# One gate instead of two in each four gathers of GpSimd, layers 1 and 3 of a graph network

## The chip, the cores and the metric

The kernel runs on one core of a Trainium2 chip. The metric is the device time of one execution in microseconds (us); lower is better. Engines are named as the profile names them: PE is TensorE's matrix multiplication, PEld its weight load, DVE VectorE, ACT ScalarE, POOL GpSimd, SP SyncE.

## What is computed

A graph of 6250 nodes and 106250 edges, sorted by destination, passes through four layers. Each normalizes the nodes' rows of 256 numbers and adds a message-passing result. Layers 1 and 3 are attention layers, here layer 1's core:

```python
z = jnp.einsum('nd,hdf->nhf', h, W)
es = jnp.einsum('nhf,hf->nh', z, a_src)
ed = jnp.einsum('nhf,hf->nh', z, a_dst)
e = jax.nn.leaky_relu(es[src] + ed[dst], SLOPE)
m = jax.ops.segment_max(e, dst, num_segments=N)
ex = jnp.exp(e - m[dst])
denom = jax.ops.segment_sum(ex, dst, num_segments=N)
alpha = ex / safe
out = jax.ops.segment_sum(alpha[:, :, None] * z[src], dst, num_segments=N)
```

Layer 1 has 4 heads, layer 3 has 8 and a self-loop at every node. Layer 0 is an equivariant convolution with weights that a small network computes for every edge, layer 2 a weighted sum over the edges. All four gather rows of a table by the edges' sources.

## The kernel before, in words

The edges are cut into 880 steps of up to 128 edges, each step within one tile of 128 destination nodes. A step's sum over its edges is one product on TensorE: a 0/1 matrix (`one`, which edge goes to which node) with the gathered rows (`G`), into a bank of PSUM (`pM`), from which DVE adds it to the node tile's running sum (`acc`).

Layers 1 and 3 are both `edge_attention` (L225). It goes through the steps in 28 chunks of C = 32 (the last has 16), and everything in a chunk goes by fours, C4 = 8 of them. `G` holds two chunks. In iteration a the engines do two things at once: they prepare chunk a (`mark` makes the 0/1 matrices, `turn` and `pick` bring each edge's destination score) and they finish chunk b = a - 1 (`scores`, the maxima, `weigh` multiplies the gathered rows by the attention weights, `scatter` at L548 is the product on TensorE, `add` at L423 the running sum on DVE). TensorE may be R = 3 steps ahead of DVE, since there are three banks. It counts each finished product up on the semaphore `s_m`; DVE waits for it before each sum, and TensorE waits for `s_acc`, DVE's count, before it reuses a bank.

POOL issues the gathers, one indirect transfer of 128 rows a step (L290, from `table` by the indices `ib`). A four q of chunk a may be overwritten when the same four of chunk a - 2 is summed up, so POOL first waits for `s_m` (L283). An instruction of POOL's own, a product of one number by itself into `gate` (L285), carries that wait and counts `s_i` up. A second gate of the same kind stands ahead of the third gather of each four (L286 to L290):

```python
for j in range(4 * q, 4 * q + 4):
    if j % 4 == 2:
        v = 4 * C4 + w
        pool.tensor_tensor(gate[0:1, v:v + 1], ..., ALU.mult).then_inc(s_i, 1)
    pool.indirect_dma_start(G[:, par * C + j, 0:ROW], None, tab, ...)
```

ScalarE writes the next chunk's indices into the half of `ib` that chunk a - 1 used (`fetch_next`, L515), once `s_i` says that the gates of chunk a - 1 are over. DVE waits for the gathers themselves (`s_g`) at the start of `scores`.

The other layers are written in other functions. Layer 2 (`edge_sum`, L591, with `gather_rows`, L181) has a gate (L192) and then four gathers (L193), TensorE's product at L655, DVE's sum at L635, four banks. Layer 0 gathers at L1323 without gates, each gather behind a wait for ScalarE, with TensorE's product at L1447 and DVE's sum at L1408. The layers run one after the other: 0, 1, 2, 3.

The order on each engine is written out by hand, and the chunks are unrolled, so the order of instructions on an engine is that of the code.

Of the kernel before, what the change touches and what calls it, by code (L numbers as in the profile page):

```python
# [17 lines left out]
P = 128  # L18
# [18 lines left out]
def build(nc, a, out):  # L37
# [4 lines left out]
    F32, I32, BF16 = mybir.dt.float32, mybir.dt.int32, mybir.dt.bfloat16  # L42
    ALU = mybir.AluOpType
# [66 lines left out]
    with top:  # L110
# [39 lines left out]
        def freed(eng, sem, value):  # L150

            if not (type(value) is int and value <= 0):
                eng.wait_ge(sem, value)
# [71 lines left out]
        def edge_attention(H, tab, acc, W, node_sc, slope, zero_to, loops):  # L225


            C, C4, R, NB = 32, 8, 3, 2
# [4 lines left out]
            with Stage() as se:  # L233
                G = se.sb("G", [P, 2 * C, W])
                one = se.sb("one", [P, 2 * C, P])
                oneT = [se.sb(f"oneT{j}", [P, 4, P]) for j in range(NB)]
                ib, gate = se.sb("ib", [P, 2 * C], I32), se.sb("gate", [1, 6 * C4])
                thr = se.sb("thr", [P, 3, KP + 1])
                relj = se.sb("relj", [P, NC])
                brk = [se.sb(f"brk{j}", [P, V + 1]) for j in range(2)]  # L240
# [16 lines left out]
                s_R, s_f, s_bt, s_al, s_msg, s_m, s_acc, s_rs, s_v, s_z, s_rows, s_i = (  # L257
                    se.sem(n) for n in ("s_R", "s_f", "s_bt", "s_al", "s_msg", "s_m", "s_acc", "s_rs", "s_v", "s_z", "s_rows", "s_i"))
# [5 lines left out]
                def over_chunks(eng, do):  # L264

                    for a_ in range(NC + 1):
                        do(a_, a_ % 2, C if a_ < NC - 1 else TAIL if a_ < NC else 0, 0 if a_ == 0 else TAIL if a_ == NC else C)
# [5 lines left out]
                with nc.Block() as block:  # L273
                    @block.gpsimd
                    def _(pool):
                        pool.memset(gate[:, :], 1.0).then_inc(s_i, 1)
                        pool.wait_ge(s_i, 1)

                        def gather(a_, par, n_a, n_b):
                            for q in range(n_a // 4):  # L280
                                if q == 0:
                                    pool.wait_ge(s_ib, a_ + 1)
                                freed(pool, s_m, C * a_ - 2 * C + 4 * q + 4)  # L283
                                w = par * C4 + q
                                pool.tensor_tensor(gate[0:1, w:w + 1], gate[0:1, 3 * C4:3 * C4 + 1], gate[0:1, 3 * C4:3 * C4 + 1], ALU.mult).then_inc(s_i, 1)  # L285
                                for j in range(4 * q, 4 * q + 4):  # L286
                                    if j % 4 == 2:
                                        v = 4 * C4 + w
                                        pool.tensor_tensor(gate[0:1, v:v + 1], gate[0:1, 3 * C4:3 * C4 + 1], gate[0:1, 3 * C4:3 * C4 + 1], ALU.mult).then_inc(s_i, 1)
                                    pool.indirect_dma_start(G[:, par * C + j, 0:ROW], None, tab,  # L290
                                                            bass.IndirectOffsetOnAxis(ap=ib[:, par * C + j:par * C + j + 1], axis=0)
                                                            ).then_inc(s_g[par * C4 + q], 16)
                        over_chunks(pool, gather)
# [166 lines left out]
                    @block.scalar  # L460
                    def _(act):
                        def fetch(c, par):
                            nc.scalar.activation(ib[:, par * C:(par + 1) * C], srcI[:, ds(C * c, C)], ACT.Copy).then_inc(s_ib, 1)

                        def turned(a_, par, q):
                            x = C4 * a_ + q
                            act.wait_ge(s_tt, x + 1)
                            freed(act, s_d, x - NB + 1)
                            nc.scalar.activation(oneT_of(a_, par, q)[:, :, :], pT[q % 2][:, :, :], ACT.Copy).then_inc(s_tc, 1)  # L469

                        def oneT_of(a_, par, q):
                            return oneT[q % 2]

                        def chunk(a_, par, n_a, n_b):
                            b_, mq = a_ - 1, n_a // 4
                            if n_b:
                                if loops:
                                    act.wait_ge(s_xs, b_ + 1)
                                    for g in range(GR):
                                        ins = nc.scalar.activation(self_s[:, g * P:(g + 1) * P].rearrange("p (h k) -> p k h", h=4)[:, 0:n_b, :],  # L480
                                                                   pD[:, 0:n_b, 4 * g:4 * g + 4], ACT.Copy)
                                    ins.then_inc(s_ds, 1)
                                act.wait_ge(s_t, b_ + 1)
                                ins = nc.scalar.activation(gK[:, :], pX[:, 0:V], ACT.Copy)
                                if loops:
                                    ins = nc.scalar.activation(dK[:, :], pX[:, V:2 * V], ACT.Copy, scale=2.0)
                                ins.then_inc(s_kc, 1)
                                if n_a:
                                    fetch_next(a_, par)
                            else:  # L490
                                fetch(0, 0)
                                fetch(1, 1)
                            for q in range(min(3, mq)):
                                turned(a_, par, q)
                            if n_b:
                                act.wait_ge(s_dr, b_ + 1)
                                nc.scalar.activation(r[:, :], dr[:, :], ACT.Exp).then_inc(s_er, 1)
                                act.wait_ge(s_df, (2 * b_ + 1) if loops else b_ + 1)
                                nc.scalar.activation(e[:, :], e[:, :], ACT.Exp).then_inc(s_ex, 1)
                                if loops:  # L500
                                    act.wait_ge(s_df, 2 * b_ + 2)
                                    nc.scalar.activation(dK[:, :], dK[:, :], ACT.Exp).then_inc(s_ex, 1)
                                act.wait_ge(s_bt, b_ + 1)
                                for g in range(GR):
                                    for w in range(2 if loops else 1):
                                        ins = nc.scalar.activation(G[:, (1 - par) * C:(1 - par) * C + n_b, D + w * H + 4 * g:D + w * H + 4 * g + 4],
                                                                   pX[:, w * V + g * P:w * V + (g + 1) * P].rearrange("p (h k) -> p k h", h=4)[:, 0:n_b, :],
                                                                   ACT.Copy)
                                ins.then_inc(s_al, 1)
                            for q in range(3, mq):  # L510
                                turned(a_, par, q)

                        def fetch_next(a_, par):
                            if not (type(a_) is int and a_ + 1 >= NC):
                                act.wait_ge(s_i, 2 * C4 * a_ + 1)  # L515
                                fetch(a_ + 1, 1 - par)
                        over_chunks(act, chunk)

# [352 lines left out]
        with Stage() as st0:  # L871
# [405 lines left out]
            with Stage() as st:  # L1277
                acc = st.sb("acc0", [P, NT, 2 * D])
                with Stage() as se:
# [12 lines left out]
                    s_w, s_z, s_c, s_i, s_y, s_v, s_p = (se.sem(n) for n in ("s_w", "s_z", "s_c", "s_i", "s_y", "s_v", "s_p"))  # L1292
# [244 lines left out]
        with Stage() as s12:  # L1537
            acc = s12.sb("acc1", [P, NT, D + H1])
            x_sb = acc[:, :, 0:D]
            with Stage() as st1:  # L1540
                F1 = D // H1
                sc_d = st1.sb("sc_d", [P, NT, H1])
                with Stage() as st:
# [32 lines left out]
                    def dve_end(dve, n, j, pO, row, aux, s_ae, b):  # L1576
# [3 lines left out]
                    node_stage(1, x_in, rstd, shift, [D, 2 * H1], lambda w, b: [], [0, 0], act_end, dve_end,  # L1580
                               [(lambda n: table[1][ds(n * P, P), :], lambda row, aux: row[:, :])], ready={0: wz, 1: wa}, RW=D + H1)
                edge_attention(H1, table[1], acc, D + H1, sc_d, 0.01, -1000.0, False)
                with Stage() as st:
                    CH = NT // 5
# [73 lines left out]
        with Stage() as st3:  # L1658
            acc = st3.sb("acc3", [P, NT, D + 2 * H3])
            edge_attention(H3, table[3], acc, D + 2 * H3, score3, 0.2, None, True)  # L1660
            x_sb = st3.sb("x_sb", [P, NT, D])
            rsg, brow = st3.sb("rsg", [P, D]), st3.sb("brow", [P, D])
# [12 lines left out]
            with Stage() as st:  # L1675
# [4 lines left out]
                v = [st.sb(f"v{j}", [P, D]) for j in range(4)]  # L1680
# [246 lines left out]
```

## Time and profile before

| what | value |
|---|---|
| three runs | 7538.39, 7539.2, 7542.97 us, median 7539.2 |
| profiled execution | 7536.15 us, span 7534.4 us, mean granted TensorE clock 0.774 |
| PE busy | 5222.4 us (69%) |
| DVE busy | 4750.9 us (63%) |
| POOL busy | 3667.3 us (49%), 4676 instructions |
| ACT busy | 2098.0 us (28%) |
| GpSimd's transfers (queue q0) | 474.81 MB, 22.3% of the 16 engines' span |

Busy time is a sum over all layers. A group of instructions is given as its count, its busy time, the mean duration of one in ns, and the time that its engine sat idle just before such an instruction, with what ended most of that idle time. A releaser is inferred from semaphore events and can be only the last of several. In a timeline a row is one or more instructions in a row, with the start, the time they took and the idle time before them in brackets. Ends of TensorE's products are modelled.

### The profile page before, as it was taken

How to read it: one execution, taken by the hardware profiler on the slowest of the kernel's cores; microseconds unless marked ns; L12 is line 12 of the kernel's file. 1: busy time of each engine (PE TensorE's matmuls, PEld its weight loads, DVE VectorE, ACT ScalarE, POOL GpSimd, SP SyncE). 2: the span in 40 equal slices, each digit the busy share in tenths (PEclk: the TensorE clock that was granted, in tenths of full speed). 3: DMA queues.
4: the chain of work that ended last, by engine and by line, in shares of the span. 5: the costliest groups of instructions: out<-in, count | busy, mean ns of one | idle time of the engine just before them, and what ended most of it. 6: DMA issues, size and time to landing. Idle time of an engine off the chain costs nothing. (4 is left out here: it accounts for less than half of the span.)

```text
span 7534.4 us, 82186 instructions
## 1 busy us (share of the span) xinstructions
PE 5222.4 (69%) x19641; PEld 3525.6 (47%) x19641; DVE 4750.9 (63%) x10529; ACT 2098.0 (28%) x5877; POOL 3667.3 (49%) x4676
## 2 busy tenths in 40 slices
PE   3899999995576766677555555547366666666567
PEld 3544444444455555555333333324355555555356
DVE  6799999995255555556644444455366666666765
ACT  3688888882211000001200000002011111111233
POOL 2355555550355655555076766650555555555010
PEclk9899999998666666766766776669566766667788
DMA  5322222223322222222233333321322222222201
GB/s 181 95 85 85 85 85 84 86 85 108 92 76 80 82 80 78 79 81 72 72 94 90 92 92 91 91 75 57 96 76 77 77 76 78 78 80 78 63 18 35
DMA packets 332444, 618.62 MB, mean 82 GB/s; under 512 B 94778, under 2 KB 207704, under 8 KB 331630
## 3 DMA queue, kind: packets, MB, share of 16 engines
q0 software_dynamic: 171200, 474.81, 22.3%
q1 hardware_dynamic: 153656, 132.87, 5.7%
q10 hardware_dynamic: 7200, 6.56, 0.3%
q8 instruction: 147, 2.41, 0.1%
q14 instruction: 241, 1.97, 0.1%
HBM read 553.62 MB, written 67.57 MB: 82 GB/s over the span
## 5 line engine op out<-in xcount | busy, mean ns | idle before, releaser
L290 POOL DMA_INDIRECT G<-table,ib x1760 | 1699.9, 966 | 425.8 <-issue 425.7
L548 PE MATMUL pM<-G,one 128*128 128x260 f32 (+1 forms) x3520 | 1300.4, 510 | 718.0 <-issue 415.8
L423 DVE TENSOR_TENSOR acc<-acc,pM 128x260 f32 (+1 forms) x1760 | 758.4, 431 | 1098.2 <-PE pM L548 458.7
L548 PEld LDWEIGHTS pM<-G,one 128*128 128x128 f32 x3520 | 781.5, 246 | 1073.6 <-issue 531.9
L1323 POOL DMA_INDIRECT G<-table,srcI x880 | 830.9, 944 | 754.1 <-ACT zt L1347 591.2
L655 PE MATMUL pM<-G,one 128*128 128x256 f32 x1760 | 676.4, 524 | 559.1 <-DVE one L628 391.6
L193 POOL DMA_INDIRECT G<-table,ib x880 | 841.3, 956 | 234.9 <-issue 234.9
L1447 PE MATMUL pM<-zt,one 128*128 128x512 f32 x1760 | 935.0, 612 | 3.1 <-DVE zt L1395 2.1
L1347 ACT ACTIVATE zt<-G,a4S 128x128 f32<-128x128 f32 x2640 | 856.7, 389 | 0.0
L469 ACT ACTIVATE oneT<-pT 128x512 f32<-128x512 f32 x440 | 261.3, 597 | 1976.7 <-PE pT L534 1094.6
L655 PEld LDWEIGHTS pM<-G,one 128*128 128x128 f32 x1760 | 393.1, 250 | 834.5 <-DVE one L628 546.2
L635 DVE TENSOR_TENSOR acc<-acc,pM 128x256 f32 x880 | 370.2, 421 | 480.9 <-PE pM L655 321.0
L1408 DVE TENSOR_TENSOR acc<-acc,pM 128x512 f32 x880 | 597.1, 679 | 71.6 <-issue 60.3
L413 DVE TENSOR_TENSOR G<-G,pX 128x512 f32<-128x512 f32 (+1 forms) x660 | 543.8, 858 | 44.1 <-issue 44.1
L285 POOL TENSOR_TENSOR gate<-gate 1x1 f32<-1x1 f32 x440 | 82.0, 186 | 975.9 <-PE pM L548 895.4
L1438 PEld LDWEIGHTS pE<-w2s,hid 100*128 100x128 f32 x1760 | 336.3, 191 | 424.6 <-issue 423.5
L1438 PE MATMUL pE<-w2s,hid 100*128 100x256 f32 x1760 | 527.7, 381 | 0.0
L534 PE MATMUL pT<-ident,one 128*128 128x128 f32 x1760 | 379.8, 363 | 101.7 <-issue 70.5
L1344 ACT ACTIVATE zt<-G,a4S 128x256 f32<-128x256 f32 x880 | 437.5, 497 | 0.0
L1447 PEld LDWEIGHTS pM<-zt,one 128*128 128x128 f32 x1760 | 306.0, 189 | 241.9 <-issue 171.1
L1389 DVE TENSOR_TENSOR zt<-pE,zt 128x768 f32<-128x768 f32 x440 | 417.9, 950 | 0.0
L540 PEld LDWEIGHTS pD<-sc_d,oneT 128*128 128x128 f32 x1760 | 330.1, 271 | 148.3 <-issue 135.0
(320 smaller groups left out, 6915.6 us busy)
## 6 DMA issues: line engine op xcount, KB each, us to landing
G<-table,ib POOLq DMA_INDIRECT x2640
far<-step_rec SPq DMA_DIRECT2D x224, 64.0 KB
G<-table,srcI POOLq DMA_INDIRECT x880
table<-row SPq DMA_DIRECT2D x100, 128.0 KB
table<-row SPq DMA_DIRECT2D x50, 132.0 KB
table<-row SPq DMA_DIRECT2D x50, 130.0 KB
base<-aux SPq DMA_DIRECT2D x50, 128.0 KB
bs<-base SPq DMA_DIRECT2D x50, 128.0 KB
```

What stands on the lines that cost most here:

```text
L193: pool.indirect_dma_start(G[j][:, :], None, rows, bass.IndirectOffsetOnAxis(ap=ib[:, j:j + 1], axis=0)).then_inc(s_g[j], 16)
L290: pool.indirect_dma_start(G[:, par * C + j, 0:ROW], None, tab, bass.IndirectOffsetOnAxis(ap=ib[:, par * C + j:par * C + j + 1], axis=0)).t ...
L413: ins = nc.vector.tensor_tensor(z, z, w.unsqueeze(3).broadcast_to([P, 4, 4, F]), ALU.mult)
L423: nc.vector.tensor_tensor(to, to, pM[j % R][:, :], ALU.add).then_inc(s_acc, 1)
L548: nc.tensor.matmul(pM[j % R][:, :], one[:, par * C + j, :], G[:, par * C + j, :], start=True, stop=True).then_inc(s_m, 1)
L655: nc.tensor.matmul(pM[j % R][:, :], one[j % R][:, :], G[j][:, :], start=True, stop=True).then_inc(s_m, 1)
L1323: pool.indirect_dma_start(G[:, k % GS, :], None, table[0], bass.IndirectOffsetOnAxis(ap=srcI[:, k:k + 1], axis=0)).then_inc(s_g[k % GS], 16)
L1344: nc.scalar.activation(zt[:, zi:zi + 4, :], g, ACT.Copy, scale=a4S[:, 0, k:k + 1])
L1347: ins = nc.scalar.activation(zt[:, to, :], g[:, 0:m + 2:m + 1, :], ACT.Copy, scale=a4S[:, 1 + m, k:k + 1])
L1408: nc.vector.tensor_tensor(to, to, pM[k % 2][:, :], ALU.add).then_inc(s_acc, 1)
L1438: nc.tensor.matmul(pE[q % 2][:, s, :, :], hid[q % 2][:, s, :], w2s[:, :], start=True, stop=True).then_inc(s_e, 1)
L1447: nc.tensor.matmul(pM[k % 2][:, :], one[q % 2][:, s, :], z_of(q)[:, s, :, :], start=True, stop=True).then_inc(s_m, 1)
```

## The change

The second gate of each four is left out. Its numbers in `gate` go, so the buffer gets smaller. `s_i` is counted up once for each four instead of twice, and the count that ScalarE waits for is adapted.

```diff
-                ib, gate = se.sb("ib", [P, 2 * C], I32), se.sb("gate", [1, 6 * C4])
+                ib, gate = se.sb("ib", [P, 2 * C], I32), se.sb("gate", [1, 4 * C4])
...
                                 for j in range(4 * q, 4 * q + 4):
-                                    if j % 4 == 2:
-                                        v = 4 * C4 + w
-                                        pool.tensor_tensor(gate[0:1, v:v + 1], gate[0:1, 3 * C4:3 * C4 + 1], gate[0:1, 3 * C4:3 * C4 + 1], ALU.mult).then_inc(s_i, 1)
                                     pool.indirect_dma_start(G[:, par * C + j, 0:ROW], None, tab,
...
                             if not (type(a_) is int and a_ + 1 >= NC):
-                                act.wait_ge(s_i, 2 * C4 * a_ + 1)
+                                act.wait_ge(s_i, C4 * a_ + 1)
                                 fetch(a_ + 1, 1 - par)
```

POOL's order at the start of layer 1, before (L285 and L289 are the two gates, L290 the gathers):

```order
L276 MEMSET gate 1x48
L285 TENSOR_TENSOR gate<-gate 1x1
L290 DMA G<-table,ib 128x260 x2
L289 TENSOR_TENSOR gate<-gate 1x1
L290 DMA G<-table,ib 128x260 x2
L285 TENSOR_TENSOR gate<-gate 1x1
L290 DMA G<-table,ib 128x260 x2
```

The same place in the changed kernel, whose lines below L286 stand three lines higher:

```order
L276 MEMSET gate 1x32
L285 TENSOR_TENSOR gate<-gate 1x1
L287 DMA G<-table,ib 128x260 x4
L285 TENSOR_TENSOR gate<-gate 1x1
L287 DMA G<-table,ib 128x260 x4
```

Nothing has moved; the four gathers of a four follow each other.

## Rows read from the trace of the kernel before

**Rows 1.** Page: groups; count, busy us, mean ns, idle us before them and releaser.

```profile
L290 POOL DMA_INDIRECT G<-table,ib x1760 | 1699.9, 966 | 425.8 <-issue 425.7
...
L423 DVE TENSOR_TENSOR acc<-acc,pM 128x260 f32 (+1 forms) x1760 | 758.4, 431 | 1098.2 <-PE pM L548 458.7
...
L1408 DVE TENSOR_TENSOR acc<-acc,pM 128x512 f32 x880 | 597.1, 679 | 71.6 <-issue 60.3
```

**Rows 2.** Line L285: duration of one, then idle us before it and times, by releaser.

```profile
L285 POOL TENSOR_TENSOR gate<-gate x440: 182/183/459, 1968.7 to 6962.9; 1x1 f32<-1x1 f32 x147
...
  PE pM L548: 895.4, 117
  DMA G<-table,ib: 42.5, 22
  DMA G<-table,srcI: 30.3, 15
```

**Rows 3.** Timeline of POOL, layer 1: start, us, instruction, idle before.

```profile
2606.58 0.18 POOL L285 TENSOR_TENSOR gate<-gate 1x1 f32<-1x1 f32 x1 [13.48 <-PE pM L548]
...
2621.41 0.95 POOL L290 DMA_INDIRECT G<-table,ib  x1 [0.30 <-issue]
2624.34 0.18 POOL L285 TENSOR_TENSOR gate<-gate 1x1 f32<-1x1 f32 x1 [1.98 <-DMA G<-table,srcI]
...
2663.33 0.18 POOL L285 TENSOR_TENSOR gate<-gate 1x1 f32<-1x1 f32 x1 [11.28 <-PE pM L548]
```

**Rows 4.** Timeline of PE and DVE in the same run of gathers, layer 1.

```profile
2613.72 1.48 PE L548 MATMUL pM<-G,one 128*128 128x260 f32 x6
2619.91 1.17 PE L548 MATMUL pM<-G,one 128*128 128x260 f32 x2 [4.71 <-issue]
...
2608.05 0.42 DVE L423 TENSOR_TENSOR acc<-acc,pM 128x260 f32 x1
...
2611.42 0.42 DVE L423 TENSOR_TENSOR acc<-acc,pM 128x260 f32 x1
...
2619.43 0.43 DVE L423 TENSOR_TENSOR acc<-acc,pM 128x260 f32 x1 [4.55 <-DMA G<-table,srcI]
2621.57 0.42 DVE L423 TENSOR_TENSOR acc<-acc,pM 128x260 f32 x1 [1.72 <-issue]
2624.36 0.43 DVE L423 TENSOR_TENSOR acc<-acc,pM 128x260 f32 x1 [2.37 <-DMA G<-table,srcI]
```

**Rows 5.** Groups of POOL, whole span: the gates that are left out.

```profile
L289 POOL TENSOR_TENSOR gate<-gate 1x1 f32<-1x1 f32 x440 | 83.5, 190 | 7.6 <-issue 0.3
```

**Rows 6.** Timeline of POOL, layer 1, one four of gathers and the next gate.

```profile
2641.70 0.18 POOL L285 TENSOR_TENSOR gate<-gate 1x1 f32<-1x1 f32 x1 [1.89 <-PE pM L548]
...
2643.32 0.95 POOL L290 DMA_INDIRECT G<-table,ib  x1 [0.30 <-issue]
...
2646.86 0.18 POOL L285 TENSOR_TENSOR gate<-gate 1x1 f32<-1x1 f32 x1
```

**Rows 7.** Timeline of POOL, layer 2, one four of gathers and the next gate.

```profile
4008.93 0.18 POOL L192 TENSOR_TENSOR gate<-gate 1x1 f32<-1x1 f32 x1 [2.89 <-ACT ib L169]
...
4014.01 0.18 POOL L192 TENSOR_TENSOR gate<-gate 1x1 f32<-1x1 f32 x1
```

**Rows 8.** Timeline of PE and DVE, layer 2, in a long run of gathers.

```profile
4043.15 0.70 PE L655 MATMUL pM<-G,one 128*128 128x256 f32 x2
...
4042.41 0.42 DVE L635 TENSOR_TENSOR acc<-acc,pM 128x256 f32 x1 [1.00 <-PE pM L655]
...
4045.24 0.42 DVE L635 TENSOR_TENSOR acc<-acc,pM 128x256 f32 x1 [2.15 <-PE pM L655]
...
4048.07 0.42 DVE L635 TENSOR_TENSOR acc<-acc,pM 128x256 f32 x1 [2.15 <-PE pM L655]
...
4051.60 0.42 DVE L635 TENSOR_TENSOR acc<-acc,pM 128x256 f32 x1 [2.85 <-PE pM L655]
```

**Rows 9.** Timeline of POOL, layer 0: a gather after one of the longer waits.

```profile
703.71 0.95 POOL L1323 DMA_INDIRECT G<-table,srcI  x1 [1.63 <-ACT zt L1347]
```

## The prediction, made before the changed kernel ran

> **What bounds the kernel now.** I read three things in this order: the groups of the profile's page, POOL's own waits at its gates, and the timeline of one stretch of layer 1, of layer 2 and of layer 0. The page's groups say where the changed code stands [rows 1]: the 1760 gathers of layers 1 and 3 keep POOL 1699.9 us busy, while the running sums on DVE (L423) sit idle for 1098.2 us, most of it put down to TensorE. Neither engine is full, so these layers are bounded by a chain of signals and not by one engine's work.
>
> POOL's waits [rows 2] show who holds whom. POOL waits at the gate of L285 for TensorE 895.4 us in all, and 37 more waits of about 2 us (42.5 and 30.3 us) are put down to transfers. So POOL has time to spare: a gate costs 183 ns, and an operation left out on POOL mostly lengthens a wait. There are 440 gates at L285, eight in a chunk of 32 gathers, so 55 chunks. 117 + 22 + 15 = 154 waits, of which one in each chunk is the long one of 11 to 14 us at the chunk's turn. That leaves 99 short waits, about two in a chunk.
>
> What such a short wait ends is seen in one run of gathers in layer 1 [rows 3]: POOL goes from 2606.58 without a break through 12 gathers, the last at 2621.41, and gets its next gate only at 2624.34. In the same run TensorE and DVE begin well and then stop [rows 4]. From 2608.05 to 2611.42, four sums take 3.37 us, 0.84 us each. TensorE's next three steps (six passes from 2613.72) are over by 2615.20 by the modelled ends, yet DVE starts the sum of the first of them at 2619.43 after 4.55 us idle, and the next two at 2621.57 and 2624.36. TensorE itself then waits 4.71 us for the sum to free a bank. The results were there; the signal that they were there came late, and all of it at once when POOL paused. The row's releaser, a transfer, is only the last event before the sum; the sum waits for TensorE's count.
>
> So in layers 1 and 3 the late signals in long runs of gathers set the pace: three sums in 10.6 us from 2613.72 to 2624.36, where the free pace is 0.84 us a sum.
>
> **The change, part by part.**
>
> *The gate at L289 goes, 440 times* [rows 5]. Its busy time is 83.5 us, but POOL doesn't gain that. With the gate, four gathers take from gate to gate 2646.86 - 2641.70 = 5.16 us [rows 6]. Without it the next gather starts 0.30 us after the one before, as inside each pair. Layer 2 has just that order, one gate and four gathers, and takes 4014.01 - 4008.93 = 5.08 us [rows 7]. So each gate left out gives POOL 0.08 us, 35 us in all. Of that, the last run of each chunk is followed by the long wait, which swallows it. What can count is the 99 runs of 12 gathers that end in a short wait: three of these gates each, 99 x 3 x 0.08 = **24 us less**, if the next run begins as soon after the last gather as now.
>
> *The order of the gathers.* Four gathers now follow each other without another operation between them. What that does to TensorE's signals no row of layers 1 and 3 shows, so I bound it from both sides by the two nearest stretches. In layer 2, where POOL already issues in that order, the sums in a long run start at 4042.41, 4045.24, 4048.07 and 4051.60, 3.06 us apart on average, with TensorE's steps over long before (the one of 4043.15 by 4043.85, and DVE's next sum only at 4045.24) [rows 8]. In layer 1, with a gate before each pair, the three late sums are 2.14 and 2.79 us apart, 2.47 on average [rows 4]. If layers 1 and 3 take on layer 2's spacing, each run's two late intervals grow by 0.6 us, 1.2 us a run and 119 us in 99 runs. That is the upper end. The lower end is nothing: layer 2 differs in other things too (four banks instead of three, no picking in between), and the spacing may come from those. A gain by the spacing I leave out as an end of its own: denser gathers have no row that shows fewer late signals, and layer 0, whose gathers are broken by waits like that of 1.63 us [rows 9], has sums that sit idle for 71.6 us in 880 [rows 1]: the more room between the gathers, the less lateness.
>
> Between 0 and 119 us I take half, **60 us more**. The row nearest to the new order is layer 2's, which speaks for the whole; but a run ends with POOL's pause in any case, which lets all signals through at once and cuts the last interval short, and that speaks for less.
>
> *The wait of ScalarE at L515* now asks for 8 x a + 1 instead of 16 x a + 1 counts: both say that the gates of chunk a - 1 are over. Behind that wait stand ScalarE's next indices and its copies for TensorE, so a longer one would hurt, but the chunk's gathers are issued while the chunk before is summed, an iteration earlier. The long wait of 11 to 14 us that POOL has behind it covers it. If that cover went, the price would be POOL's own lateness. I cost it at nothing. *The gate's buffer* shrinks from 48 to 32 words; its fill at the start is two operations in all: nothing.
>
> *The sum*: -24 + 60 = +36 us. The profiled execution took 7536.15 us, which gives 7572. The median of the three runs is 3.05 us above it, so I forecast **7575 us**.
>
> A rule stands against this. The row shows sums that start 4.55 us after DVE was free while gathers run [rows 4]. The Trainium skill, "SBUF — State Buffer", section "Who interferes with whom", states that a DMA never contends with a compute engine. By that rule the gathers' spacing could not touch TensorE's signals, and only the 24 us would be left; here the rows leave it open, since what is late is a signal and not an access to SBUF.
>
> **Rivals.**
>
> 1. *The pace of POOL decides, and the signals stay as they are: faster.* The late signals come through when POOL pauses, and POOL pauses when its released gathers are issued. Then a run of 12 gathers that is 3 x 0.08 us shorter brings the next one forward by as much, and the 24 us are kept: 7515 us. For it: the run, the pause of about 2 us and the next run follow each other regularly [rows 2, 3]. Against it: layer 2's wider spacing. It decides if the late sums stay about 2.5 us apart. The rule above would give the same time.
>
> 2. *The wait takes all of it: no change.* POOL's 895.4 us of waits grow by 35 us and nothing else moves: 7539 us. For it: the third run of each chunk is hidden that way already. Against it: the next run's start depends on the last gather, about twice a chunk.
>
> 3. *Layer 2's spacing comes in full: much slower.* 119 - 24 = +95 us, 7634 us. It is the far end of the forecast's own case.
>
> That the change might not do what it says is excluded: the order of POOL's instructions shows 440 fewer gates and the same gathers, and the other engines' orders stay as they were.
>
> **How the numbers follow.** About 0.2%, 15 us, is what a measurement of this kernel can tell from no change, so below 7524 counts as faster and above 7554 as slower. Slower by late signals, from a quarter to all of the 119 us, has 0.50. Rival 1 has 0.30; rival 2, with the cases in which the two terms cancel, 0.20. Cases of both signs hold most of the chance, so the forecast's own range is 7554 to 7634. The whole range goes from rival 1 with all 440 gates counted (7539 - 35 = 7504, rounded to 7505) to the full spacing, 7634.
>
> **What would show it.** Right: in layers 1 and 3 the group of gathers keeps its count and its 0.97 us; from gate to gate four gathers take 5.08 us; DVE's idle time before L423 grows above 1098.2 us by some 60 us; the late sums in a run stand nearer to 3 us apart; layers 0 and 2 keep their times. Wrong: the sums' idle time falls or stays, and the runs of 12 gathers follow each other 0.24 us sooner (rival 1); POOL's waits at L285 grow by about 35 us and the stages keep their length (rival 2). The whole account is wrong if the runs break up otherwise, say into 8 or 16 gathers, for then a run's pause, not its spacing, has changed, or if time moves in layer 0 or 2, whose code is the same.

## The result, and the profile after

The changed kernel took 7563.4 us (median of 20 runs) beside 7541.6 us of the kernel before on the same chip (20 runs): ratio 1.0028, 95% interval 1.0021 to 1.0035. It is slower by some 22 us. The prediction said 7575 us, slower.

In the changed kernel every line below the edit stands three lower: L290 is now L287, L423 is L420, L548 is L545, L1408 is L1405. First the page: the span, and the groups that answer to [rows 1] (count, busy us, mean ns, idle us before them and releaser).

```profile
span 7560.0 us, 81746 instructions
...
L287 POOL DMA_INDIRECT G<-table,ib x1760 | 1684.3, 957 | 491.0 <-issue 491.0
...
L420 DVE TENSOR_TENSOR acc<-acc,pM 128x260 f32 (+1 forms) x1760 | 758.4, 431 | 1116.9 <-PE pM L545 455.2
...
L1405 DVE TENSOR_TENSOR acc<-acc,pM 128x512 f32 x880 | 597.1, 679 | 71.6 <-issue 56.8
```

The sums of layers 1 and 3 sit idle for 18.7 us more (1098.2 to 1116.9), not 60, and 11.6 of these stand in layer 1 (557.1 to 568.7). Layer 0's group is as it was, to the tenth. The waits of POOL at its gate L285, over the whole span (us, times), answer to [rows 2]:

```profile
L285 POOL TENSOR_TENSOR gate<-gate x440: 182/183/461, 1971.0 to 6986.8; 1x1 f32<-1x1 f32 x147
...
  PE pM L545: 958.3, 130
  DMA G<-table,srcI: 36.3, 17
  DMA G<-table,ib: 28.8, 14
```

POOL waits 62.9 us longer for TensorE, and in 130 pieces instead of 117. Where, the same view tells by layer. The kernel before, its waits for TensorE in layer 1 and in layer 3:

```profile
  PE pM L548: 409.6, 62
...
  PE pM L548: 485.8, 55
```

The changed kernel, layers 1 and 3:

```profile
  PE pM L545: 419.0, 62
...
  PE pM L545: 539.3, 68
```

Layer 3 has 53.5 of the 62.9 us. The length of the layers shows the same. The 880 sums of layer 3 in the kernel before, with their first and last start:

```profile
L423 DVE TENSOR_TENSOR acc<-acc,pM x880: 427/438/440, 5406.8 to 7048.8; 128x272 f32 x176
```

and in the changed kernel:

```profile
L420 DVE TENSOR_TENSOR acc<-acc,pM x880: 427/438/440, 5411.9 to 7074.8; 128x272 f32 x176
```

That is 1642.0 us before and 1662.9 us after, 20.9 us more of the 25.6 us by which the spans differ. Layer 1 takes 1541.9 us before (2087.3 to 3629.2) and 1541.4 us after (2089.5 to 3630.9). Layer 2, whose code is the same, takes 1270.0 and 1275.4 us, which is within its scatter: the other seven traces from chips like this one (below) give 1269.2 to 1274.4 us.

What DVE waits for in layer 3 says more than the sum over both layers. The kernel before, its sums and the first operation of the maxima, which waits for ScalarE's copy of TensorE's transposed scores:

```profile
L423 DVE TENSOR_TENSOR acc<-acc,pM 128x272 f32 x880 | 384.7, 437 | 541.1 <-DMA G<-table,ib 244.8 <-PE pM L548 203.4 <-DVE acc L423 52.1
...
L346 DVE SCALAR_TENSOR_TENSOR e<-gK 128x256 f32<-128x256 f32 x28 | 11.9, 426 | 12.0 <-ACT dK L486 7.0 <-issue 5.0
```

The changed kernel:

```profile
L420 DVE TENSOR_TENSOR acc<-acc,pM 128x272 f32 x880 | 384.7, 437 | 548.2 <-PE pM L545 233.7 <-DMA G<-table,ib 214.9 <-DVE acc L420 53.9
...
L343 DVE SCALAR_TENSOR_TENSOR e<-gK 128x256 f32<-128x256 f32 x28 | 11.9, 426 | 21.8 <-ACT dK L483 18.8 <-issue 3.0
```

So of the 20.9 us that layer 3 is longer, 7.1 stand before the sums and 9.8 before the maxima.

How a chunk can break up, the timeline of POOL shows in one of layer 3 of the changed kernel (start, us, instruction, idle before).

```profile
5602.23 0.18 POOL L285 TENSOR_TENSOR gate<-gate 1x1 f32<-1x1 f32 x1 [15.98 <-PE pM L545]
...
5607.62 0.18 POOL L285 TENSOR_TENSOR gate<-gate 1x1 f32<-1x1 f32 x1
...
5612.71 0.18 POOL L285 TENSOR_TENSOR gate<-gate 1x1 f32<-1x1 f32 x1
...
5620.45 0.18 POOL L285 TENSOR_TENSOR gate<-gate 1x1 f32<-1x1 f32 x1 [2.67 <-PE pM L545]
...
5626.15 0.18 POOL L285 TENSOR_TENSOR gate<-gate 1x1 f32<-1x1 f32 x1 [0.64 <-PE pM L545]
...
5645.54 0.95 POOL L287 DMA_INDIRECT G<-table,ib  x1 [0.30 <-issue]
5669.44 0.18 POOL L285 TENSOR_TENSOR gate<-gate 1x1 f32<-1x1 f32 x1 [22.95 <-PE pM L545]
```

Four gathers take 5612.71 - 5607.62 = 5.09 us from gate to gate, where [rows 6] had 5.16: the gain of 0.08 us is there. The run of 12 gathers from 5602.23 is followed by one of only 4 (5620.45 to 5626.15), a pause of 0.64 us, and one of 16 up to 5646.5. This chunk lasts 67.2 us (5602.23 to 5669.44), where the 27 steps from chunk to chunk in this layer take 61.3 us on average, (7046.5 - 5392.0) / 27 by DVE's first operation of each. It is an example and not the rule: counted over layer 3, a run ending where over 0.5 us lie between two gathers, the kernel before has 45 runs of 12, 22 of 8, 13 of 4 and 3 of 16, the changed one 43, 24, 19 and 2.

### The profile page after: what moved, and what is told of

It is laid out like the page before. It is cut to its first block and busy times, and to the rows that moved or that the text cites. A ratio compares the mean times of both kernels' runs of the same rounds, so it can differ in the third digit from the quotient of the medians.

```text
span 7560.0 us, 81746 instructions
## 1 busy us (share of the span) xinstructions
PE 5220.7 (69%) x19641; PEld 3535.3 (47%) x19641; DVE 4752.9 (63%) x10529; ACT 2097.9 (28%) x5877; POOL 3570.4 (47%) x4236
## 5 line engine op out<-in xcount | busy, mean ns | idle before, releaser
L287 POOL DMA_INDIRECT G<-table,ib x1760 | 1684.3, 957 | 491.0 <-issue 491.0
L545 PE MATMUL pM<-G,one 128*128 128x260 f32 (+1 forms) x3520 | 1296.4, 510 | 735.2 <-issue 344.2
L420 DVE TENSOR_TENSOR acc<-acc,pM 128x260 f32 (+1 forms) x1760 | 758.4, 431 | 1116.9 <-PE pM L545 455.2
L545 PEld LDWEIGHTS pM<-G,one 128*128 128x128 f32 x3520 | 794.9, 248 | 1080.3 <-issue 451.2
L652 PEld LDWEIGHTS pM<-G,one 128*128 128x128 f32 x1760 | 384.9, 246 | 841.3 <-DVE one L625 544.8
L1405 DVE TENSOR_TENSOR acc<-acc,pM 128x512 f32 x880 | 597.1, 679 | 71.6 <-issue 56.8
L285 POOL TENSOR_TENSOR gate<-gate 1x1 f32<-1x1 f32 x440 | 82.2, 187 | 1030.5 <-PE pM L545 958.3
```

Source lines behind the costliest of these rows:

```text
L420: nc.vector.tensor_tensor(to, to, pM[j % R][:, :], ALU.add).then_inc(s_acc, 1)
L545: nc.tensor.matmul(pM[j % R][:, :], one[:, par * C + j, :], G[:, par * C + j, :], start=True, stop=True).then_inc(s_m, 1)
L652: nc.tensor.matmul(pM[j % R][:, :], one[j % R][:, :], G[j][:, :], start=True, stop=True).then_inc(s_m, 1)
L1405: nc.vector.tensor_tensor(to, to, pM[k % 2][:, :], ALU.add).then_inc(s_acc, 1)
```

## Experiments

All kernels are the changed one with the number of small operations set ahead of each gather. GP lists how many stand ahead of each of a row of four (or eight) gathers; each has its own element of the gate's buffer and its own count. After the first diff only the lines that say what is different are shown; the buffer's elements and ScalarE's count, which follow from GP, are not shown again. H is 4 in layer 1. The first four were run together on one chip, the next four on another, three on a third and the last on a fourth.

### Which layer: the first two, and the same again

```diff
+            GP = (1, 0, 0, 0) if H == 4 else (1, 0, 1, 0)
+            GN = sum(GP)
-                ib, gate = se.sb("ib", [P, 2 * C], I32), se.sb("gate", [1, 4 * C4])
+                ib, gate = se.sb("ib", [P, 2 * C], I32), se.sb("gate", [1, 2 * GN * C4 + 1])
-                                pool.tensor_tensor(gate[0:1, w:w + 1], gate[0:1, 3 * C4:3 * C4 + 1], gate[0:1, 3 * C4:3 * C4 + 1], ALU.mult).then_inc(s_i, 1)
                                 for j in range(4 * q, 4 * q + 4):
+                                    for i in range(GP[j % 4]):
+                                        pool.tensor_tensor(gate[0:1, w:w + 1], gate[0:1, 2 * GN * C4:2 * GN * C4 + 1], gate[0:1, 2 * GN * C4:2 * GN * C4 + 1], ALU.mult).then_inc(s_i, 1)
+                                        w += 2 * C4
-                                act.wait_ge(s_i, C4 * a_ + 1)
+                                act.wait_ge(s_i, GN * C4 * a_ + 1)
```

> The second small operation is left out in layer 1 alone, and stands in layer 3 as in the kernel before. Theory 'crowding' (without the operation TensorE's signals come later in the runs of gathers, and the trace of the changed kernel shows the loss in layer 3 alone: first to last sum 1642.0 to 1662.8 us, layer 1 1541.9 to 1541.4): same as the kernel before, about 7541 us, within 4 us. Rival 'two equal halves' (each layer costs the same per gate, and one profiled run misled): about 7552 us. Rival 'GpSimd's pace' (the operations left out save 0.08 us each on the path): about 12 us below before, 7530 us.

Measured: ratio 1.0066 (1.0048 to 1.0083), 7678.4 us beside 7627.9 us. None of the three.

```diff
-            GP = (1, 0, 0, 0) if H == 4 else (1, 0, 1, 0)
+            GP = (1, 0, 1, 0) if H == 4 else (1, 0, 0, 0)
```

> The second small operation is left out in layer 3 alone, and stands in layer 1 as before. Theory 'crowding' as the trace of the changed kernel splits it: all of the loss, about 7563 us. Rival 'two equal halves': about 7552 us. Rival 'GpSimd's pace': about 7530 us; then the loss would have come from layer 1 or from the layer between.

Measured: ratio 1.0049 (1.0032 to 1.0065), the way that the theory had it (7563 us is a ratio of 1.0028), but more. But on this chip the kernel before itself took 7627.9 us, 1.1% more than on the first, and I had also made the gate's buffer 17 or 33 words wide instead of 48, so that the buffers behind it moved. So I took the kernel before and the changed kernel to another chip, and made the first two again with the buffer's old width.

Next the kernel before, without an edit.

> The kernel before, unchanged, for a trace from the chip on which the next three run. On the chip of the first four experiments its median was 7628 us, 1.1% over the 7541.6 us of the first chip. Theory 'a chip's own lateness': layers 0 as on the first chip (sums end near 1722 us), and the difference stands in layers 1 to 3. Rival: it is spread over all stages in proportion.

Measured: 7538.2 us in its one run; the kernel before took 7544.5 us here (median of 17). This was a chip like the first, so the question could be asked only the other way round, from the first four traces: layer 0's last sum starts there at 1721.2 to 1724.7 us (1721.7 before, 1725.5 here), and layer 2 takes 1283.0 to 1285.7 us (1272.8 here). So what the slower chip adds stands behind layer 0, as the first theory said. What it is stays open: DVE's sums take 431 ns on both, and the gathers of one and the same kernel, the first experiment's, 960 ns on the slower chip and 961 on a faster one, so it is waiting and not work.

The changed kernel, without an edit.

> The changed kernel, unchanged. If the small operation's effect is the same on another chip: ratio 1.0028 to the kernel before. If layers 1 and 3 each lose what the first two experiments lost on their chip (0.66% and 0.49%) and the losses add: ratio 1.011. If the loss depends on how the two layers' patterns fall: anything between.

Measured: ratio 1.0044 (1.0026 to 1.0061), and in layer 3 1671.6 us. The loss is there again.

```diff
-            GP = (1, 0, 0, 0) if H == 4 else (1, 0, 1, 0)
+            GP = (1, 0, 0, 0, 1, 0, 0, 0) if H == 4 else (1, 0, 1, 0, 1, 0, 1, 0)
-                ib, gate = se.sb("ib", [P, 2 * C], I32), se.sb("gate", [1, 2 * GN * C4 + 1])
+                ib, gate = se.sb("ib", [P, 2 * C], I32), se.sb("gate", [1, 48])
```

> The second small operation left out in layer 1 alone, as in the first experiment, but with the gate buffer 48 elements wide in both layers as in the kernel before, so that no other buffer moves. Theory 'the operation itself': as in the first experiment, ratio 1.005 to 1.008. Rival 'the first experiment's loss came from buffers that moved by 60 bytes': ratio within 0.002 of 1.

Measured: ratio 1.0003 (0.9991 to 1.0014). By this expectation the moved buffers had been to blame in the first experiment; the chip was a third possibility that I had not named, so the first kernel was run once more below.

```diff
-            GP = (1, 0, 0, 0, 1, 0, 0, 0) if H == 4 else (1, 0, 1, 0, 1, 0, 1, 0)
+            GP = (1, 0, 1, 0, 1, 0, 1, 0) if H == 4 else (1, 0, 0, 0, 1, 0, 0, 0)
```

> The second small operation left out in layer 3 alone, the gate buffer 48 elements wide in both layers as in the kernel before. The kernel with it left out in layer 1 alone came out at a ratio of 1.0003 (0.9991 to 1.0014) and the changed kernel at 1.0028 and 1.0044. Theory 'layer 3 alone loses': ratio 1.0025 to 1.0045. Rival 'the two together, or the smaller gate buffer': ratio within 0.0015 of 1.

Measured: ratio 1.0034 (1.0021 to 1.0046). With the buffer as before, leaving the operation out in layer 3 alone costs all that the change costs.

The first experiment's kernel, without an edit.

> The first experiment's kernel again, gate buffers of 17 and 33 elements, on another chip. Theory 'the chip' (its 1.0066 came from that chip, on which the kernel before took 7628 us): ratio within 0.002 of 1 here, as with the buffer of 48 elements (1.0003), if the kernel before takes about 7540 us. Rival 'the buffers that moved by 60 bytes': ratio 1.005 to 1.008 again.

Measured: ratio 1.0009 (0.9999 to 1.0019), the kernel before at 7546.1 us. So it was the chip and not the buffers: on the slower chip layer 1 loses as well (1610.3 us with one operation, 1553.0 to 1575.4 us with two or more in the other three kernels there), on the other three chips it doesn't. This kernel now has a trace from either kind of chip, which answers the question above the direct way: layer 0 takes 1422.9 us on the slower and 1421.9 here, layer 1 1610.3 and 1547.6, layer 2 1285.7 and 1269.3, layer 3 1691.5 and 1654.9.

The layers' lengths (first to last start of the sums) and POOL's waits for TensorE at the gates, from the traces of the faster chips:

| kernel | layer 1 | wait, times | layer 3 | wait, times |
|---|---|---|---|---|
| before, two operations in both | 1541.9 | 409.6, 62 | 1642.0 | 485.8, 55 |
| before again | 1533.5 | 392.2, 57 | 1648.6 | 508.0, 66 |
| left out in layer 1 alone | 1532.3 | 407.4, 62 | 1644.0 | 483.9, 54 |
| left out in layer 1 alone, again | 1547.6 | 433.9, 69 | 1654.9 | 508.8, 57 |
| left out in layer 3 alone | 1547.0 | 403.6, 59 | 1655.8 | 527.1, 64 |
| changed | 1541.4 | 419.0, 62 | 1662.9 | 539.3, 68 |
| changed again | 1543.6 | 426.0, 66 | 1671.6 | 558.3, 75 |

One trace scatters by 10 to 15 us, and the one taken again is of a longer execution than most (7566 us, median 7552). The groups of layer 3 stand apart all the same, if barely in length: 1642.0 to 1654.9 us with two operations and 1655.8 to 1671.6 us with one, 16 us more on average, and POOL waits 483.9 to 508.8 us for TensorE with two and 527.1 to 558.3 us with one, 45 us more. In layer 1 the wait grows by 19.8 us, and the length stays (1540.8 and 1541.2 us on average).

220 operations left out give POOL 17.6 us in a layer, by 0.08 each. What POOL doesn't work in a layer, it waits. With the waits put down to transfers counted too, POOL's waits at the gates grow by 19.1 us in layer 1, about the gain, and by 35.5 us in layer 3, about the gain and the 16 us by which the layer is longer. So the growth of POOL's wait follows from the layer's length and doesn't explain it.

Where the 16 us stand, DVE's waits in layer 3 show in part. Before the sums they are 541.1, 538.4, 542.0 and 542.6 us with two operations and 544.8, 548.2 and 539.4 with one, 3 us more on average. Before the maxima they are 12.0, 19.1, 11.8 and 20.6 us with two and 19.9, 21.8 and 41.6 with one, 12 us more on average, though the two groups touch. So most of the loss is not at the sums.

### Place or time, and one operation more

```diff
+            GP = (2, 0, 0, 0)
```

> Both small operations stand ahead of the four gathers, none ahead of the third. GpSimd has as many instructions as in the kernel before. Theory 'crowding by time' (what counts is GpSimd's time for four gathers, wherever the operation stands): as the kernel before, about 7541 us. Rival 'place' (what counts is that no more than two gathers stand back to back): as the changed kernel, about 7563 us, or some us above it.

Measured: ratio 0.9971 (0.9955 to 0.9987), on the slower chip, where the two expectations are ratios of 1.000 and 1.003. Both operations ahead of four uninterrupted gathers are a little better than one ahead of each pair. The rival 'place' falls: four gathers in a row do no harm if the pause ahead of them is longer. Why it is even a little better was not tested.

```diff
+            GP = (1, 1, 1, 1)
```

> A small operation ahead of each of the four gathers, in layers 1 and 3: two more per four than in the kernel before, three more than in the changed one. Theory 'crowding': each further operation gives what the first one gave, 22 us for 440 of them, so about 44 us below the kernel before, 7498 us; at the least below 7535 us. Rival 'GpSimd's pace' (each operation costs 0.08 us on the path of 99 runs of 12 gathers, 6 more per run): about 48 us above the kernel before, 7590 us.

Measured: ratio 0.9996 (0.9982 to 1.0010). Neither: the operations give nothing more, and they cost nothing on the path either, so both the straight line of the one and the pace of the other are wrong. The timeline of POOL in that kernel shows why so little changes:

```profile
2403.82 0.18 POOL L289 TENSOR_TENSOR gate<-gate 1x1 f32<-1x1 f32 x1
2404.15 0.98 POOL L291 DMA_INDIRECT G<-table,ib  x1 [0.15 <-issue]
2405.15 0.18 POOL L289 TENSOR_TENSOR gate<-gate 1x1 f32<-1x1 f32 x1
2405.48 0.98 POOL L291 DMA_INDIRECT G<-table,ib  x1 [0.15 <-issue]
```

From the end of one gather (2405.13) to the next (2405.48) are 0.35 us, where two gathers without an operation between them stand 0.30 us apart. A single operation goes into room that is there anyway.

### A real pause

```diff
+            GP = (10, 0, 0, 0, 1, 0, 0, 0)
-                ib, gate = se.sb("ib", [P, 2 * C], I32), se.sb("gate", [1, 48])
+                ib, gate = se.sb("ib", [P, 2 * C], I32), se.sb("gate", [1, 96])
```

> Ahead of every second four gathers of layers 1 and 3 ten small operations stand in place of one, some 2 us of GpSimd's time, none ahead of the third gather. In the traces TensorE's signals come late from 7 to 8 us into a run of back-to-back gathers, and a pause of 2 us ends it. Theory 'crowding, ended by a pause': runs of 8 gathers last 10.2 us, late sums of layers 1 and 3 fall to less than half of their some 120, and the time to below the kernel before by 100 to 250 us (ratio 0.967 to 0.987). Rival 'small operations are no pause': late signals stay, and GpSimd's 1.8 us for every eight gathers lie partly on the path: ratio 1.00 to 1.03.

Measured: ratio 0.9768 (0.9745 to 0.9790), 7371.8 us beside 7544.5 us. Operations that do nothing but take time make the kernel faster by 173 us. The timeline of POOL shows the pause that they make, 5535.42 to 5537.07, 1.65 us:

```profile
5534.47 0.95 POOL L290 DMA_INDIRECT G<-table,ib  x1 [0.30 <-issue]
5535.44 1.48 POOL L289 TENSOR_TENSOR gate<-gate 1x1 f32<-1x1 f32 x10
5537.07 0.98 POOL L290 DMA_INDIRECT G<-table,ib  x1 [0.15 <-issue]
```

and the waits at the gates of layer 3 show what it does for POOL, where the table has 54 to 75 pieces:

```profile
L289 POOL TENSOR_TENSOR gate<-gate x1127: 182/183/618, 5289.9 to 6780.6; 1x1 f32<-1x1 f32 x188
...
  PE pM L548: 304.3, 24
```

There is one wait a chunk left, the long one; the 32 gathers of a chunk go through without a stop. Call a sum late that starts 2 us or more after both its step's modelled end and DVE's operation before. Counted over all rows of the traces, layers 1 and 3 had 119 late sums of 463 us in all in the kernel before (106 and 435 us in its second trace), 121 and 505 us in the changed kernel (111 and 484 us), and here 61 and 181 us: half, and not less than half, of the number, but much less of the time. DVE's idle time before the sums falls from 1091.4 us in the kernel before on this chip to 970.0, and the granted clock between the first and the last sums is nearly the same (0.69 and 0.70 there in layers 1 and 3, 0.70 and 0.71 here), so it isn't the clock.

The 181.5 us between this span and that of the kernel before on the same chip (7536.4 and 7354.9) are 17.1 us in layer 1 and 55.1 us in layer 3, and about 55 us at the start of each: layer 1's first sum starts at 2090.7 us there and at 2035.4 us here. I had not looked at that start. First TensorE in the kernel before, in the trace of the rows above, where that sum starts at 2087.3 us:

```profile
1994.35 1.86 PE L540 MATMUL pD<-sc_d,oneT 128*128 x8 [5.14 <-issue]
1996.07 1.09 PE L534 MATMUL pT<-ident,one 128*128 128x128 f32 x4
2036.42 1.86 PE L540 MATMUL pD<-sc_d,oneT 128*128 x8 [39.26 <-issue]
...
2038.15 1.09 PE L534 MATMUL pT<-ident,one 128*128 128x128 f32 x4
```

ScalarE in the same stretch, which copies those transposes, four at a time:

```profile
2035.69 0.60 ACT L469 ACTIVATE oneT<-pT 128x512 f32<-128x512 f32 x1 [41.48 <-DMA a_pad<-zf]
2058.82 0.60 ACT L469 ACTIVATE oneT<-pT 128x512 f32<-128x512 f32 x1 [22.54 <-DMA a_pad<-zf]
```

the last of POOL's gathers there:

```profile
2051.29 0.94 POOL L290 DMA_INDIRECT G<-table,ib  x1 [0.43 <-issue]
```

and TensorE in the kernel with the pauses:

```profile
1997.00 1.09 PE L534 MATMUL pT<-ident,one 128*128 128x128 f32 x4
1998.87 1.86 PE L540 MATMUL pD<-sc_d,oneT 128*128 x8 [0.77 <-ACT oneT L469]
2000.59 1.09 PE L534 MATMUL pT<-ident,one 128*128 128x128 f32 x4
2002.46 1.87 PE L540 MATMUL pD<-sc_d,oneT 128*128 x8 [0.77 <-issue]
```

The transposes of 1996.07 are over at 1997.16, and their copy begins at 2035.69, 38.5 us later. Before that copy ScalarE waits for two counts, that of the transposes and that of the products of an earlier turn, both TensorE's, so the transfer that the row names is not what it waited for. The trace also keeps the times at which semaphores were counted up, and the transposes' count came at 2035.66: the reader wasn't slow, the count itself came late. In the other direction nothing is late: the copy is over at 2036.29, and TensorE goes on at 2036.42.

All that time POOL issues the 64 gathers of the first two chunks, which wait for nobody. With a pause after every eighth the same chain runs at 3.6 us a turn in these rows. So a signal can be late not by some 4 us, as the runs of 12 had suggested, but by tens of us. How long does not follow from the gathers' end alone: this one came 16.5 us before POOL was done with its last gather (2052.23), and the next, for the transposes that are over at 2039.24, let the copy begin at 2058.82, 6.6 us after that.

```diff
-            GP = (10, 0, 0, 0, 1, 0, 0, 0)
+            GP = (5, 0, 0, 0, 5, 0, 0, 0)
```

> Five small operations ahead of every four gathers, where the kernel with ten and one ahead of every eight (ratio 0.977) had 11 for eight: nearly the same time of GpSimd, cut into pauses of some 0.9 us after 5.1 us of gathers, where that kernel's were 1.63 us after 10.2 us. Theory 'time in all' (the share of time without gathers counts): as that kernel, ratio 0.972 to 0.982. Rival 'length of one pause' (a short pause leaves TensorE's signals late): ratio 0.99 to 1.01, over 90 late sums of more than 2 us in layers 1 and 3, and the first sum of layer 1 as late after its memset as in the kernel before (116 us, against 64 us with ten).

Measured: ratio 0.9897 (0.9881 to 0.9912), between the two. The trace says why: the two gains part. The starts are as with ten (layer 1's first sum 72.2 us after the first gate, 66.0 us with ten, 118.6 us before), so pauses of 0.93 us after four gathers are enough there. In the layers' length nothing is gained: 1546.2 and 1652.4 us, within the table's scatter, though late sums are 103 of 304 us only. The lateness isn't smaller there, it comes in smaller pieces: with sums counted from 0.3 us of lateness on, this kernel has 691 of 843 us and the kernel before 367 of 737 us, and DVE's idle time before the sums is 1101.8 us, where it was 1098.2.

```diff
-                        act.wait_ge(s_gt, (k + ahead - u + 8) // 4)
+                        act.wait_ge(s_gt, (k - j) // 8 * 11 + [-1, 0, 10, 11][j // 4] + 1)
-                    h = j // 4
-                    pool.tensor_tensor(gate[0:1, h:h + 1], gate[0:1, 4:5], gate[0:1, 4:5], ALU.mult).then_inc(s_gt, 1)
+                    for h in (range(0, 10), range(10, 11), range(11, 21), range(21, 22))[j // 4]:
+                        pool.tensor_tensor(gate[0:1, h:h + 1], gate[0:1, 22:23], gate[0:1, 22:23], ALU.mult).then_inc(s_gt, 1)
```

> The kernel with ten small operations and one ahead of every eight gathers in layers 1 and 3 (ratio 0.9768), and the same now in layer 2, where one stood ahead of each four. There a run of 16 gathers lasts 20.3 us and the pause after it 2.7 to 3.4 us; GpSimd waits only some 152 us in the whole layer, and nine further operations for 110 groups of eight take about 147 us by the 1.33 us that nine of them added. Theory 'crowding': late sums fall in layer 2 as well, and the time by 20 to 60 us below that kernel, ratio 0.969 to 0.975. Rival 'GpSimd becomes the bound of layer 2': its gathers and pauses then take 1264 us of the layer's 1271 us in one piece, and whatever it still waits for comes on top: ratio 0.977 to 0.990.

Measured: ratio 0.9854 (0.9833 to 0.9874), 7510.4 us beside 7623.7 us. This was again a slower chip, on which the kernel without layer 2's pauses wasn't run, so the ratio doesn't say what they cost. The group of layer 2's gates says whether POOL has become the bound:

```profile
L192 POOL TENSOR_TENSOR gate<-gate 1x1 f32<-1x1 f32 x1210 | 187.5, 186 | 19.1 <-ACT ib L169 14.5 <-issue 0.7
```

It has, in layer 2: 19.1 us of waiting are left of 151.6 in the kernel before, and the layer takes 1284.4 us, what it took on the other slower chip without them (1283.0 to 1285.7). So the pauses there take up POOL's room, and no gain is seen, although layer 2's late sums by the same count fall to 36 of 80 us, from 127 of 334 in the kernel before. Fewer late sums don't shorten a layer that something else bounds. That the ratio fell where the rival had it is no proof, since layers 1 and 3 are longer on such a chip too (1569.8 and 1671.4 us). Of the kernels run the fastest beside the kernel before is the one with pauses in layers 1 and 3 alone, at 0.9768.

## Why the prediction came out as it did

**What bounds the layers.** That TensorE's signals come late while POOL issues gathers back to back is right: a pause alone takes 2.3% off the kernel. But most of that, some 110 of 181.5 us, stands at the start of the two layers, in the first two chunks, which I had missed; a row with 39.26 us of idle TensorE stood in the trace. In the chunks behind, which I had read from one run of 12 gathers, the long pause gives 72 us, and the short one, which cuts the lateness up without making it less, gives nothing. How much of these chunks' time the late signals cost in all is not shown. One reading was wrong too: the late signals do not come "all at once when POOL paused". Two of the three late sums [rows 4] start at 2619.43 and 2621.57, while POOL issues until 2622.36.

**The gates left out on POOL.** 0.08 us each, as forecast: 5.09 us from gate to gate. The step behind it failed: of the 24 us that were to reach the path nothing did. The runs got shorter and POOL's waits longer, in layer 1 by about as much as POOL gained. There rival 2 describes what happened.

**The order of the gathers, 60 us.** This step failed, in its size and in its mechanism. The 60 us were to stand in DVE's idle time before the sums. It grew by 18.7 us, and by 8.6 us in the second pair of traces, and mostly in layer 1 (11.6 and 7.5 us), which lost nothing. The lateness of the sums didn't grow where the loss is: late sums of layer 3 are 242 and 219 us before and 244 and 222 us after; the rise over both layers (463 to 505 us, and 435 to 484 us) is layer 1's alone, and counted from 0.3 us on there is none (737 to 739 us, and 714 to 708). It isn't the order in itself either: both operations ahead of four uninterrupted gathers were a little better than one ahead of each pair. The sign that would have told that the whole account is wrong, runs broken up otherwise, shows in single chunks and not clearly over a layer: in layer 3 runs of 12 are 45, 42, 47 and 43 with two operations and 43, 43 and 38 with one, runs of 4 are 13, 18, 9 and 11, and 13, 19 and 26.

**Only layer 3 loses.** The forecast spread the loss evenly over 99 runs of both layers. On three of the chips layer 1 lost nothing, and leaving the operation out in layer 3 alone costs 1.0034, the whole change. What makes layer 3 some 16 us longer stays open. What the traces do show is that 3 of these stand before the sums and about 12 before the maxima, in a wait that the prediction doesn't name. That on a slower chip layer 1 loses too suggests a layer near a limit, but no run tested that.

**The sum.** +36 us forecast, +21.8 measured: -24 was 0, and what took the place of the +60 was some 22 that come, for the most part, from elsewhere. That the time stood in the range and moved the right way was in good part luck. The chances don't quite fit that range either: a quarter of the 119 us, less 24, is +6, which is 7545 and not 7554; it takes a third to get there.

**Rivals.** Rival 1 (7515 us) fell: POOL's pace is not what decides, for four operations instead of two cost nothing and ten for every eight gathers make the kernel faster. Rival 2's mechanism holds in layer 1 alone. Rival 3, layer 2's spacing in full, is far off.

**ScalarE's wait and the smaller buffer.** Nothing, as costed: with the buffer at its old width the loss in layer 3 is the same, and ScalarE's idle time before the copies of the indices is 27.9 us before and 27.6 us after, all of it in two pieces at a layer's start.

**The rule that stood against it.** "DMA never contends with a compute engine", and the same section of the Trainium skill, "SBUF — State Buffer", "Who interferes with whom", says that TensorE waits on no one. Carried over to signals, that would have given 7515 us and no gain from a pause; the runs have +21.8 us and -173 us. As a rule on accesses to SBUF it is not touched, since no row shows one that waited. The Trainium skill, "Perfetto Trace Analysis", section "Tensor Engine Instruction (MATMUL, LD_WEIGHTS)", says that the end of a TensorE row is estimated and that its signal goes out only after PSUM has acknowledged the last write. The 38.5 us between a row's end and its reader agree with that, and the count at 2035.66 leaves open which of the steps is held up: the write, its acknowledgement or the signal. No run tells either whether POOL's issuing holds it up or the transfers that it starts.

## What to carry to other kernels

When an engine has slack, ask what its instructions do to the others before making it faster; here GpSimd's idle operations were worth more than its speed. Look at the longest idle piece of an engine, not only at the commonest: one row of 39 us said more than 99 waits of 2 us. A count over a threshold can fall because pieces got smaller, so look at the whole idle time beside it. And an engine's longer wait may only repeat that the stage got longer. Where a change is within half a percent, settle on which chip and in which stage it shows, since the same edit cost 0.66% on one chip and nothing on another.

## What the runs showed that I had not expected

- While GpSimd issues 64 gathers with 0.30 to 0.34 us between them, a signal of TensorE comes 38.5 us after the modelled end of its work (48.9 us in the changed kernel: transposes over at 2003.58, their copy at 2052.51), while ScalarE's reaches TensorE in 0.13 us.
- A pause of 0.93 us after every four gathers, or of 1.65 us after every eight, ends that at the layers' start (turns of 3.6 to 6 us); 0.35 us after each one doesn't. With four single operations layer 1's first sum starts at 2090.0 us, as in the kernel before.
- Ten 1x1 operations in a row take 1.48 us, 0.148 each, and a single one 0.18 us.
- On two of the chips the kernel before took 7624 and 7628 us, on the others 7542 to 7546 us, at the same granted clock (0.773 to 0.775 in four of the five traces from the slower ones, 0.767 in the last) and with layer 0 as fast. What differs was not found.
